# End terms of layers 3 to 7 by negation and an adding transfer, a later transfer in slots with a joint pass, and shares of the history sums evened out

### What does this kernel compute?

```python
def _attention(x, k, v):
    q = x.mean((-2, -1))
    if k is None:
        return (x, q[:, None, :], x[:, None])
    scores = jnp.einsum('bc,btc->bt', q, k) / jnp.sqrt(jnp.float32(q.shape[-1]))
    w = jax.nn.softmax(scores, axis=-1)
    ctx = jnp.einsum('bt,btchw->bchw', w, v)
    xo = x + ctx
    return (xo, jnp.concatenate([k, q[:, None, :]], axis=1), jnp.concatenate([v, xo[:, None]], axis=1))
...
for idx in range(L):
    x = jax.nn.relu(lax.conv_general_dilated(x, conv_w[idx], (1, 1), 'SAME', dimension_numbers=dn) + conv_b[idx][None, :, None, None])
    seq = x.mean((-2, -1))
    nh, nc = _dsu(seq, ht[0], ct[0], p)
    ht, ct = (nh[None], nc[None])
    h_in, c_in = (ht[-1], ct[-1])
    if idx != 0:
        hx, cx = (h_in[0], c_in[0])
        kh, _ = _dsu(k, hx, cx, p)
        k = k * kh
        pooled = v.mean((-2, -1))
        vh, _ = _dsu(pooled, hx, cx, p)
        v = v * vh[..., None, None]
    x, k, v = _attention(x, k, v)
return x
```

### What was edited?

`FIRST_ADDED` goes from 8 to 3. A task with `direct` false (layers 3 to 7 of every image but image 0) no longer has its end terms from the VectorE subtraction in `form_end`; ScalarE writes the negated map in `negate`, and GpSimd issues a transfer that adds the neighbouring columns (`add_neighbours`). In a slot with a joint pass GpSimd issues `add_end` (the transfer for `end_lo`) after everything else, no longer ahead of the joint pass. `give_heads` divides each task's history passes between its two slots: before by filling the first slot to 7.3 us, after by moving passes until neither slot can be relieved by the other.

```diff
--- before.py
+++ after.py
@@ -23,11 +23,11 @@
 FIRST_ROUND_IN = 0
 SCRATCH_FREE = FIRST_ROUND_IN + 3 * (L - 1) + 2
 QUAD = 4
-FIRST_ADDED = L
+FIRST_ADDED = 3
 PAIRS = 3
-SLOT_US = 7.3
 W_RING = 2
 STEP_US = 1.04
+ATTEND_US = 0.75
 
 
 def can_finish(done, free):
@@ -145,20 +145,36 @@
             free.append((gone + 2, t.row, (t,)))
 
 
+def fewest(t):
+
+    return 2 if t.layer == L - 1 else 1
+
+
 def give_heads():
 
     busy = [0] * (SLOTS + 8)
+    blending = [t for t in TASKS if t.blends]
     for t in TASKS:
-        busy[t.n - 1] += 0.9 if t.direct else 0.0
-        busy[t.n - (1 if t.late else 2)] += 1.0
-        busy[t.n + 1] += 0.6
+        busy[t.n + 1] += 0.57
+        busy[t.n - 1] += 0.91 if t.direct else 0.0
+        busy[t.n - (1 if t.late else 2)] += 1.1
         if t.layer:
-            busy[t.n + (4 if t.leads else 2)] += 0.75 + (STEP_US * t.layer if t.leads else 0)
-    for t in TASKS:
-        if t.blends:
-            t.head = max(min(2, t.layer), min(t.layer, int((SLOT_US - busy[t.n + 2]) / STEP_US)))
-            busy[t.n + 2] += STEP_US * t.head
-            busy[t.n + 3] += STEP_US * (t.layer - t.head)
+            busy[t.n + (4 if t.leads else 2)] += ATTEND_US + (STEP_US * t.layer if t.leads else 0)
+    for t in blending:
+        t.head = max(fewest(t), t.layer // 2)
+        busy[t.n + 2] += STEP_US * t.head
+        busy[t.n + 3] += STEP_US * (t.layer - t.head)
+    moved = True
+    while moved:
+        moved = False
+        for t in blending:
+            for d in (-1, 1):
+                more = STEP_US * d
+                if fewest(t) <= t.head + d <= t.layer and (busy[t.n + 2] - busy[t.n + 3] + more) * more < -1e-6:
+                    t.head += d
+                    busy[t.n + 2] += more
+                    busy[t.n + 3] -= more
+                    moved = True
 
 
 def give_pairs():
@@ -1234,7 +1250,7 @@
                     own_end("upd", lead3)
                 if near is not None and not near.direct:
                     add_neighbours(near)
-                if cur is not None:
+                if cur is not None and not quad:
                     add_end(cur)
                 if cur is not None and cur.late:
                     rest(cur, 0, first_rest)
@@ -1252,6 +1268,8 @@
                     joint_end(quad)
                 if follows:
                     rest(near, 1, second_rest)
+                if cur is not None and quad:
+                    add_end(cur)
 
             rest(TASKS[0], 0, first_rest)
             rest(TASKS[0], 1, second_rest)
```

### What does the profiler show before the change?

How to read it: one execution, slowest core, us unless ns; L and a number is a source line. 1 busy time by engine, 2 the same in 40 slices (tenths; PEclk the granted TensorE clock), 3 DMA queues, 4 the chain that set the end, 5 groups by cost and what they waited for, 6 DMA issues and landing times.

```text
span 2053.2 us, 33489 instructions
## 1 busy us (share of the span) xinstructions
PE 1923.1 (94%) x9947; PEld 1656.1 (81%) x9947; DVE 1708.1 (83%) x3155; ACT 1175.1 (57%) x3523; POOL 987.6 (48%) x1554
## 2 busy tenths in 40 slices
PE   7998987889999999999999999999999999999985
PEld 6787776768888878888888888888888888887864
DVE  5566677797787888888888888988888887898998
ACT  4565554455656555656566666666665666665552
POOL 3343543444455545444545555455545554555442
PEclk9999998899999999999999999999999999999998
DMA  6543332344444444444444444444444454444332
GB/s 190 154 140 101 94 89 65 84 110 126 114 125 109 126 111 112 122 126 114 123 118 125 125 126 127 132 125 123 119 119 126 124 134 117 111 115 112 97 97 67
DMA packets 86436, 239.81 MB, mean 117 GB/s; under 512 B 10410, under 2 KB 43252, under 8 KB 86260
## 3 DMA queue, kind: packets, MB, share of 16 engines
q1 hardware_dynamic: 49396, 186.28, 28.5%
q0 software_dynamic: 36864, 51.40, 15.0%
HBM read 168.70 MB, written 17.56 MB: 91 GB/s over the span
## 4 chain that ended last, share of the span: by engine, by line
PE 71%; DVE 23%; issue 3%; ACT 2%; POOL 1%; DMA 1%; DVEq 0%; ACTq 0%; SPq 0%; POOLq 0%
PE banks L573 67%; DVE hist_all L1072 13%; DVE banks L1072 2%; DVE end_terms L1032 2%; DVE banks L1005 2%; PE banks L679 1%; PE banks L624 1%; DVE mid_terms L1025 1%; DVE mid_terms L1026 1%; DVE factors L1055 1%; PE banks L667 1%; DMA x_in<-in_x 1%; POOL mid_lo L1204 0%; DVE pooled_terms L1059 0%; PE banks L651 0%
## 5 line engine op out<-in xcount | busy, mean ns | idle before, releaser
L1204 POOL TENSOR_TENSOR mid_lo<-mid_terms,mid_hi 128x392 fp32r<-128x392 f32 x512 | 541.3, 1073 | 382.8 <-DVE factors L1055 269.0
L573 PE MATMUL banks<-mid_hi,w_hi 128*128 128x378 f32 (+1 forms) x1536 | 555.6, 362 | 61.3 <-DVE hist_all L1072 47.6
L573 PE MATMUL banks<-end_terms,end_weight 128*128 128x378 f32 (+1 forms) x1536 | 562.2, 503 | 23.6 <-DVE banks L1005 23.6
L573 PE MATMUL banks<-mid_lo,w_hi 128*128 128x378 f32 (+1 forms) x1536 | 523.0, 340 | 0.0
L573 PE MATMUL banks<-mid_hi,w_lo 128*128 128x378 f32 (+1 forms) x1536 | 522.5, 340 | 0.0
L1226 POOL DMA_DIRECT2D end_lo<-end_terms x256 | 227.8, 890 | 588.8 <-ACT end_lo L879 577.7
L1072 DVE SCALAR_TENSOR_TENSOR hist_all<-hist_all,factors 128x784 f32<-128x784 f32 x429 | 459.4, 1071 | 5.6
L573 PEld LDWEIGHTS banks<-end_terms,end_weight 128*128 128x128 f32 x1536 | 291.2, 196 | 169.6 <-issue 39.0
L897 ACT ACTIVATE banks<-banks,conv_bias 128x784 f32<-128x784 f32 x217 | 192.5, 887 | 369.8 <-PE banks L573 369.5
L573 PE MATMUL banks<-end_hi,end_weight 128*128 128x378 f32 (+1 forms) x1536 | 387.7, 388 | 0.0
L573 PEld LDWEIGHTS banks<-mid_hi,w_hi 128*128 128x128 f32 x1536 | 293.9, 191 | 79.9 <-DVE hist_all L1072 61.9
(11 more groups left out here) (97 smaller groups left out, 2040.4 us busy)
## 6 DMA issues: line engine op xcount, KB each, us to landing
end_weight<-end_weights SPq DMA_DIRECT2D x256, 576.0 KB, 3.7
end_lo<-end_terms POOLq DMA_DIRECT2D x256, 196.0 KB, 3.0
x_in<-in_x SPq DMA_DIRECT2D x32, 392.0 KB, 3.6
out<-hist_all SPq DMA_DIRECT2D x32, 392.0 KB, 5.0
hist_all<-in_L_conv_conv_w SPq DMA_DIRECT2D x8, 576.0 KB, 4.6
end_weights<-hist_all SPq DMA_DIRECT2D x8, 576.0 KB, 3.1
hist_all<-in_L_conv_ih_w SPq DMA_DIRECT2D x1, 48.0 KB
hist_all<-in_L_conv_hh_w SPq DMA_DIRECT2D x1, 48.0 KB
```

Source lines behind the costliest of these rows:

```text
L573: mm = nc.tensor.matmul(bank[:, o0 * HALF:o1 * HALF], w[:, (3 * m if m < 2 else 0) + row, :], (terms if m == 3 else terms[:, m % 2])[:, (o ...
L1204: nc.gpsimd.tensor_tensor(mid_lo[t.n % 2][:, m, :], mid_terms[t.n % 2][:, m, :], mid_hi[t.n % 2][:, m, :].bitcast(f32), ALU.subtract).then ...
```

### How fast was the old version?

| | before |
|---|---|
| median of 3 runs | 2050.81 us (2050.33 to 2053.22) |
| the profiled execution's own time | 2054.97 us |
| its span | 2053.2 us |
| mean granted TensorE clock | 0.973 |
| PE busy | 1923.1 us (94%) |
| DVE busy | 1708.1 us (83%) |
| ACT busy | 1175.1 us (57%) |
| POOL busy | 987.6 us (48%) |
| mean over 16 DMA engines: hardware queue / software queue | 28.5% / 15.0% |
| chain that ended last | PE 71%, DVE 23%, issue 3% |

### What did the forecast say?

TensorE was taken to bound the kernel over most of its length, VectorE the last 90 us. Gains of 16 + 3 + 3 + 2 = 24 us less a 3 us charge gave net 21 us: 2030 us; no range, but 2065 us as the other side.

### Did it help?

Slower: a run takes 1.9% more time than it did.

| | before | after |
|---|---|---|
| median of the same comparison | 2051.82 us | 2088.34 us |
| ratio, 95% interval | | 1.0191 (1.0154 to 1.0228) |
| span of the profiled execution | 2053.2 us | 2086.2 us |
| mean granted clock | 0.973 | 0.982 |
| PE / DVE / ACT / POOL busy | 1923 / 1708 / 1175 / 988 us | 1940 / 1693 / 1276 / 1159 us |

The kernel became 1.9% slower. Aligned by task, the change is 18.6 us ahead at task 48 (463.8 against 482.4 us, start of its end-term product), level at task 112 (963.3 against 964.0) and 35.2 us behind at task 255 (2064.9 against 2029.7). The loss is in the steady stretch, where TensorE had been full.

The account below looks back on a forecast made before the run.

Parts of the forecast that it names:

- The later transfer has a thin margin towards TensorE: Slots with a joint pass: odd plane's transfer lands about 1519.0 us, TensorE starts on it at 1518.86; 3 us charged over 64.
- VectorE is relieved of 155 end-term subtractions, and 24 us come off: End terms leave VectorE, some 141 us; gains of 16 (history steps), 3 (difference subtraction), 3 (end), 2 (clock): 24 us off.
- the 16 that I had put there: TensorE's 51 waits for a history step, 47.6 us: most shrink or vanish, about 16 us off.
- where I had put much of it: Much of TensorE's waits for history steps (47.6 us) and the difference subtraction (23.6 us) was said to fall between 300 and 500 us.
- both engines were far from full: ScalarE (from 1175 us) takes 132 us of negations, GpSimd (from 988) 140 us of issues; claimed to add little.
- Evened shares of the history passes take away the fullest slots: Division of history passes between slots: evened shares take away the fullest slots; no separate size given.
- The stated strongest way to the other side: Joint-pass slots: `end_lo` transfer lands about 0.6 us late in each of 64, 38 us, against 24 gained: 2065 us; no chance given.
- 0.38 more than I had put: GpSimd's 155 added transfer issues were put at 0.90 us each, 140 us.

### Why was the prediction wrong?

The main cause: in slots with a joint pass the `end_lo` transfer was moved behind GpSimd's other work, and in the next slot GpSimd stood still until it had landed. This order alone, put into the kernel before, made it 2088.4 us against 2047.1 (1.0196, 1.0174 to 1.0219), the same as the full change (1.0191). Removing only that wait from the full change, by counting the landings on two semaphores in turn, gave 2033.7 us, 0.9926 of before.

**The later transfer has a thin margin towards TensorE: a charge of 3 us.** This is the step that failed. The margin was worked out rightly and was as thin as said: TensorE waits 4.6 us for the landing in all. But the landing has a second reader. GpSimd's next `add_end` waits for it, and the remainders of the next task (the low parts of the middle terms) stand behind in GpSimd's order. GpSimd's waits in `add_end` for a landing went from 2.9 us before the change to 229.3 us after it, or 292.7 with those that the trace puts down to it in `add_neighbours`. The term was worth 41 us in the kernel before, not 3, and in the changed kernel removing the wait took the time from 1.0191 to 0.9926 of before, some 54 us. The source shows this wait in a line of `add_end`; I had followed only the reader on TensorE.

**How a wait of GpSimd comes to TensorE.** The delayed remainders run while VectorE forms the middle terms. In the changed kernel a middle term alone takes 565 ns, one that meets a remainder 1385 ns. That pushes back the difference subtraction, the last thing TensorE needs before the end-term product; TensorE's waits for it went from 11 to 52 in number, and between 1100 and 1700 us one slot of every four, measured between the starts of end-term products, grew from 6.86 to 8.09 us. With GpSimd writing fills in place of the remainders, so that it reads nothing, the same late transfer cost 11.8 us and not 41, the middle terms stayed at 562 ns, and from 1100 to 1700 us TensorE did 3148 products against 3155 with the early transfer, where real remainders took it from 3153 to 3051. The Trainium skill, "SBUF — State Buffer", section "Who interferes with whom", states that a VectorE instruction with two SBUF inputs contends with a GpSimd instruction that reads SBUF, not with one that only writes it. By that rule middle terms should stretch beside remainders and not beside fills, and the traces agree: 1385 against 561 ns.

**VectorE is relieved of 155 end-term subtractions, and 24 us come off.** The mechanism was right as far as it went: with the negation alone VectorE was busy 1605.9 us and not 1708.1, and TensorE's waits for a history step fell from 47.6 to 25.3 us, 22 us against the 16 that I had put there. The gain didn't reach the end: that kernel took 2049.9 us, ratio 1.0016 (1.0003 to 1.0030). Of the 47.6 us only 17.2 lay between 300 and 500 us, where I had put much of it. Two steps were missing. One is that GpSimd's 155 added issues weren't free: in slots with a joint pass (the gates of four tasks) an added one and that for `end_lo` stand ahead of it, and TensorE's waits for the updated state rose from 5.5 to 30.7 us, which is more than was won at the history steps. The other is that ScalarE's negation stands ahead of the exponentials, and VectorE's wait for these rose from 19.9 to 96.0 us; part of the time it was relieved of, it spent waiting. How much of the end time each of the two is worth wasn't measured by itself. I had asked only whether both engines were far from full.

**What the later transfer is good for.** The changed kernel took 2051.8 us with the `end_lo` transfer put back ahead of the joint pass, and 2033.7 us with it later and its landings counted on two semaphores: 18 us for the later transfer, once the wait for the landing is gone. TensorE's waits for `state` are 10.8 us there, against 30.7 with the early transfer and the old shares, so the later transfer seems to cure the first of the two missing steps; the two kernels differ in the shares as well, so this is argued and not shown. 2033.7 us is 13 us under the kernel before in the same comparison, the right way and about half of the 24 us that I had forecast as the gain. VectorE still waits 83.8 us for the exponentials there. The change as a whole loses since the later transfer brings in a larger wait than the one it shortens.

**Evened shares of the history passes take away the fullest slots.** No effect could be measured: with negation and the old order, 1.0023 of before with evened shares and 1.0016 without. I had given them no term of their own.

**The stated strongest way to the other side.** It named the right edit, and a time (2065 us) that the result still exceeds by 23 us, but the wrong path, a direct wait of TensorE of 0.6 us in each of 64 slots. That wait is 4.6 us in all.

**What stays open.** The 11.8 us that the later transfer costs even beside fills. A part of it is TensorE's wait for `end_lo` (3.0 us in 5 waits, none in the list of the kernel with fills in the old order). Nearly all of it arises ahead of task 112 and not in the steady stretch; the rest wasn't isolated. Open is also why a middle term that meets remainders takes 732 ns before and 1385 after, and up to 3.9 us: in one slot it took 2.80 us where the two remainders beside it took 2.33 together. And only 15.8 of the 33.0 us by which the span grew are idle time of TensorE; the other 17.2 stand as busy time for the same number of products.

### What carries over to other kernels?

When an issue or a transfer is moved later in an engine's program, list every wait on its completion, also the ones that only keep a semaphore's count in order, and follow what stands behind each on an in-order engine. A completion counter that two transfers could share can be split in two, and the wait that served only the count goes away. Before sending work to an engine that is half idle, look at what stands behind it in that engine's order, and at which engine it will run beside: an idle share says nothing on either.

### What did the runs show of the hardware?

- GpSimd's reads of SBUF and VectorE instructions with two SBUF inputs slow each other: the mean of a remainder rose from 1073 to 1251 ns in the changed kernel, and of a middle term beside one from 732 to 1385 ns. Even in the kernel before a middle term took 732 ns beside a remainder and 562 alone, and a history pass with both maps in SBUF 1423 ns (39 of them) against 1036; a history pass with its accumulator in PSUM took 1036 ns either way. With fills in place of the remainders (0.91 against 1.07 us each) that kernel took 2038.2 us and not 2051.8; how much of this is GpSimd's lighter load wasn't measured.
- An adding transfer took longer to land when another was still under way. In the changed kernel the median for `end_lo` was 5.7 us where an `end_terms` transfer issued earlier hadn't landed (106 of them) and 3.2 us where nothing of GpSimd's was under way (150); over all it went from 3.0 to 4.2 us, and it stayed at 3.0 us with the order alone changed.
- An adding transfer of `end_terms` took GpSimd 1.28 us to issue on average in the changed kernel, 0.38 more than I had put; the mean of the `end_lo` issues rose from 0.89 to 1.01 us, their median only from 0.88 to 0.90.
